# AdaLN transformer block on eight cores: reordering the stage between attention and the feed-forward part

## What was changed

Six edits. (1) The last context rows are transposed directly after the second projection step; SB's sums come after the rows of CB and GB. (2) The five fillers between there and the second norm's transposes are gone. (3) The transposes of the second half of the norm write to bank 1 instead of bank 5, and no longer wait for SB's values to be read. (4) GpSimd makes the lows of four w1 slices at once instead of three; the two of piece 2 then wait for h2_lo (before, everything behind the third waited for xn2). (5) The four lows of piece 3 wait for the first two pieces of masked units. (6) The second gate is copied from its bank by ScalarE, behind its copy of the rank products, instead of by VectorE.

```diff
-        BANK_CT, BANKS_O, BANKS_LN2, BANK_R = 7, [0, 2], [4, 5], 7
+        BANK_CT, BANKS_O, BANKS_LN2, BANK_R = 7, [0, 2], [4, 1], 7
...
-        EARLY_LOWS = 3
...
             for i, (n, k) in enumerate(SPLIT_W1):
                 pool.wait_ge(s_w1h, i + 1)
-                if i == EARLY_LOWS:
-
-                    pool.wait_ge(s_xn, len(NORM_DVE) + 2)
+                if i == SPLIT_W1.index((2, 2)):
+
+                    pool.wait_ge(s_h2l, 2)
+                elif i == SPLIT_W1.index((3, 0)):
+
+                    pool.wait_ge(s_hid, 2)
                 pool.tensor_tensor(w1_lo[n][:, k, :], w1[n][:, k, :], w1_hi(n, k).bitcast(F32), ALU.subtract
                                    ).then_inc(s_w1l, 1)
...
             act.activation(r_parts[:, :], ps[:, BANK_R, 0:ROWS], ACT.Copy).then_inc(s_rh, 1)
+            act.wait_ge(s_modsum, DONE[GB])
+            act.activation(gate_bc[:, 1, :], ps[:, BANKS_MOD[STEPS[GB]], :], ACT.Copy).then_inc(s_modout, 1)
...
-                elif LATER[t - KB] == GB:
-                    last = dve.tensor_copy(gate_bc[:, 1, :], src)
...
-            read_mod(STEPS[GB])
-
...
+            dve.wait_ge(s_modout, DONE[GB])
             g = gate_bc[:, 1, :]
...
             project(1)
-            mod_sums(STEPS[SB])
             transpose_context_rows(3)
             project(2)
             project(3)
             mod_rows(STEPS[CB])
             mod_rows(STEPS[GB])
-            keep_warm(3, BANK_WARM)
+            mod_sums(STEPS[SB])
             mod_sums(STEPS[CB])
-            keep_warm(2, BANK_WARM)
 
             for half in range(2):
                 pe.wait_ge(s_xn, len(NORM_DVE) + 1 + half)
-                if half == 1:
-
-                    pe.wait_ge(s_modout, DONE[SB])
```

## What the kernel has to compute

```python
mod = (silu(c) @ wmod).reshape(2, 6, 1, 512)          # c: 2 x 512, wmod: 512 x 3072
sa, ca, ga, sb, cb, gb = (mod[:, i] for i in range(6))
ga, gb = (sign(g) * maximum(abs(g), 0.25) for g in (ga, gb))   # sign(0) = +1
h = layernorm(x) * (1 + ca) + sa                      # x: 2 x 512 x 512
x = x + ga * (causal_attention(h; 32 heads of 16, rope) @ out_w + out_b)
h = layernorm(x) * (1 + cb) + sb
# feed-forward: 1792 units in 56 blocks of 32; only the unit whose low-rank
# score (h @ c1.T @ c2.T, rank 16) is the largest of its block counts
units = relu(h @ w1.T) * (first_argmax_of_block(h @ c1.T @ c2.T))
x = x + gb * (units @ w2t)
```

## Baseline

| | before |
|---|---|
| median of 3 runs | 117.72 us (117.21 to 117.81) |
| profiled execution, its own time | 117.14 us |
| its span, slowest core | 115.3 us (cores 113.8 to 115.3) |
| TensorE busy | 107.8 us (94%) |
| VectorE busy | 76.8 us (67%) |
| ScalarE busy | 64.4 us (56%) |
| GpSimd busy | 69.1 us (60%) |
| chain that ended last | TensorE 46%, DMA 12%, DMA queue 11%, VectorE 10%, ScalarE 8%, GpSimd 6% |

### Profiler output for the unedited kernel

The page is one execution under the profiler, slowest core; times in us unless marked ns, Lnnn a source line. Parts: engine busy times, 40 slices in busy tenths (PEclk is TensorE's granted clock), DMA queues, the critical chain, the costliest instruction groups (busy, mean ns, idle before and its releaser), DMA issues.

```text
span 115.3 us, 2327 instructions; the slowest of 8 cores (113.8 to 115.3 us)
## 1 busy us (share of the span) xinstructions
PE 107.8 (94%) x865; PEld 77.0 (67%) x865; DVE 76.8 (67%) x193; ACT 64.4 (56%) x113; POOL 69.1 (60%) x64
## 2 busy tenths in 40 slices
PE   6998999999997899989999999999999999999990
PEld 2443775868894786666556677877656667989870
DVE  2849618999455964599978892453659999960032
ACT  4604786750696979996799998990750002203000
POOL 7959226594899889547699999995089400000000
PEclk9999999999999999999999999999999999999999
DMA  3999999999999799999574648499000000000011
GB/s 56 156 291 292 308 340 307 274 240 315 239 252 274 182 237 382 323 296 322 214 227 156 204 168 266 151 330 344 12 3 0 0 0 0 0 6 0 0 46 46
DMA packets 13783, 20.92 MB, mean 181 GB/s; under 512 B 2070, under 2 KB 5398, under 8 KB 13772
## 3 DMA queue, kind: packets, MB, share of 16 engines
q1 hardware_dynamic: 13616, 20.63, 59.8%
q10 hardware_dynamic: 156, 0.14, 0.5%
HBM read 20.51 MB, written 0.26 MB: 180 GB/s over the span
## 4 chain that ended last, share of the span: by engine, by line
PE 46%; DMA 12%; SPq 11%; DVE 10%; ACT 8%; POOL 6%; issue 4%; DVEq 0%; POOLq 0%
DMA wq_raw<-in_qkv_w 12%; PE ps L1579 11%; PE ps L1395 5%; PE ps L1327 4%; SPq L407 4%; PE ps L1361 4%; PE ps L1429 3%; PE ps L1541 3%; ACT wm L639 3%; POOL rot L531 3%; SPq L401 2%; DVE h_lo L1054 2%; SPq L425 2%; ACT kc L689 2%; PE ps L384 2%
## 5 line engine op out<-in xcount | busy, mean ns | idle before, releaser
L525 POOL TENSOR_TENSOR wq_lo<-wq_raw,wq_hi 128x512 fp32r<-128x512 f32 x10 | 14.5, 1453 | 8.7 <-ACT wq_hi L644 8.7
L382 PE MATMUL ps<-wq_hi,h_lo 128*128 128x512 f32 x36 | 15.6, 432 | 0.1
L384 PE MATMUL ps<-wq_hi,h_hi 128*128 128x512 f32 x36 | 14.2, 394 | 0.0
L383 PE MATMUL ps<-wq_lo,h_hi 128*128 128x512 f32 x36 | 14.1, 391 | 0.0
L1243 PE MATMUL ps<-twos 128*128 128x512 f32 (+2 forms) x32 | 12.4, 538 | 1.1 <-DVE twos L821 1.1
L1579 PE MATMUL ps<-w,hid_t 128*128 128x256 f32 x56 | 12.4, 379 | 0.0
L743 ACT ACTIVATE probs<-ps 128x512 f32<-128x512 f32 (+1 forms) x16 | 11.0, 703 | 1.2 <-PE ps L1373 1.0
L1579 PEld LDWEIGHTS ps<-w,hid_t 128*128 128x128 f32 x56 | 10.5, 190 | 1.3
L1243 PEld LDWEIGHTS ps<-twos 128*128 128x128 f32 x32 | 6.1, 221 | 7.7 <-issue 6.4
L972 DVE CUSTOM_DVE_ANT_0 masked<-ps,mask_late 128x512 bf16<-128x512 f32 x16 | 10.7, 688 | 0.6 <-PE ps L1327 0.5
L594 POOL TENSOR_TENSOR w_lo<-w,w_hi_later 128x512 fp32r<-128x512 f32 (+1 forms) x8 | 8.1, 1044 | 4.4 <-DVE xn L1041 4.4
(11 more groups left out here) (158 smaller groups left out, 246.9 us busy)
## 6 DMA issues: line engine op xcount, KB each, us to landing
wm<-in_wmod SPq DMA_DIRECT2D x4, 1024.0 KB, 10.3
w<-in_w1t SPq DMA_DIRECT2D x3, 1024.0 KB, 11.8
w<-in_w2t SPq DMA_DIRECT2D x3, 1024.0 KB, 7.8
wm<-in_wmod SPq DMA_DIRECT2D x4, 512.0 KB, 9.8
wq_raw<-in_qkv_w SPq DMA_DIRECT2D x2, 1024.0 KB, 13.0
xk<-in_x_keys SPq DMA_DIRECT2D x4, 256.0 KB, 6.0
wq_raw<-in_qkv_w SPq DMA_DIRECT2D x4, 256.0 KB, 9.7
ow<-in_out_w SPq DMA_DIRECT2D x1, 1024.0 KB, 14.4
```

Of the source, the lines that this page charges most:

```text
L382: eng.matmul(out_ap, l_lo, r_hi, start=k == 0, stop=False, skip_group_check=True)
L383: eng.matmul(out_ap, l_hi, r_lo, start=False, stop=False, skip_group_check=True)
L384: mm = eng.matmul(out_ap, l_hi, r_hi, start=False, stop=k == len(lhs) - 1, skip_group_check=True)
L525: pool.tensor_tensor(wq_lo[:, n, k, :], wq_raw[:, n, k, :], wq_hi[:, n, k, :].bitcast(F32), ALU.subtract).then_inc(s_wql_pool, 1)
```

## Forecast, written ahead of the run

The prediction took TensorE's row of work as the bound, provided the row norm was ready in time. Its sum was 1.42 - 0.15 + 0.1 - 0.2, some 1.2 us, giving 116.5 us, range 115.8 to 117.2 with 8 in 10.

## Measured

New time over old: 0.987, so faster.

| | before | after |
|---|---|---|
| first comparison, medians of 4 runs | 117.77 us | 115.77 us |
| ratio, first comparison | | 0.987, interval 0.9836 to 0.9905 |
| second comparison, medians | 117.37 us | 116.09 us |
| ratio, second comparison | | 0.9897, interval 0.9864 to 0.9929 |
| span, slowest core of the profiled execution | 115.3 us | 113.7 us |

Some executions of every kernel are slower, with a lower granted clock on some cores: the ratios and their intervals leave these out, the medians of the second comparison do not, and the profile of the kernel with the fillers put back is of one, so that only its stage is read. The first comparison gave 2.0 us, the second 0.0103 x 117.37 = 1.2 us.

A forecast was written before the change was run, and what follows sets the result against it.

The forecast's parts named there:

- as was thought most likely: Whole kernel: faster was given a chance of 0.80, same 0.15, slower 0.05.
- TensorE sets the pace: Stage of the change: TensorE, busy nearly without a gap, is the limit, so work leaving its row counts.
- their full 1.42 us: Five fillers ahead of the norm's transposes: 0.87 and 0.55 us in the chain leave TensorE, 1.42 us together.
- a wait of 0.15 us: At the norm's transposes: TensorE may wait 0.1 to 0.2 us for the norm's second half; 0.15 in the sum.
- only 0.1 us of that shows: h_lo: VectorE's chain shortens by 1.3 us, but TensorE had other work beside it, so 0.1 us gained.
- The fourth early low: GpSimd's fourth early w1 low runs beside VectorE's residual add and statistics: perhaps 0.2 us lost.
- TensorE's way to the norm's transposes: Without fillers TensorE reaches the norm's transposes at about 82.9 instead of 84.3 us: about 1.25 us gained.
- h_lo: VectorE's two subtractions for h_lo: 0.9 us instead of 2.25 with GpSimd held back until they are done.
- The last four lows: GpSimd's w1 lows of the last piece, behind the second masked units: last ready at 97.4, needed at about 97.6 us.
- The danger that the prediction named: Late lows come after TensorE wants them, each subtraction stalling it: 1.5 to 2 us lost, 118.1 us; slower 0.05.
- The gate's copy: The gate's copy leaves VectorE, which has slack later; no term in the sum.

The follow-up runs named there:

- second comparison: The kernel after, unchanged, timed again beside the kernel before: ratio 0.9897 (0.9864 to 0.9929), stage 35.21 to 35.23 us.

## Afterwards

### Why the prediction was right, and where it was wrong

**What made the kernel faster.** Between the attention and the block scores (the rank products from which the block maxima are taken) two rows of work run side by side, and the later one counts. One is TensorE's own work. The other goes over VectorE: last context rows, projection, row norm (xn2), h_lo (the low part of the modulated rows, h2_lo in the text on the kernel), the low part of the rank products. Before the change the first needed about 11.9 us from the transposes of the third contexts (read where it runs without a wait, in the kernel after with the fillers put back: 11.92), the second 7.46 + 4.70 = 12.16 us. The change shortens both: the fillers' removal takes TensorE's row to 10.75 us, the earlier transpose of the last context rows takes xn2 from 7.46 to 6.63 us, and the hold of GpSimd lets h_lo take 0.76 instead of 2.25 us. Together the block scores come 12.16 - 10.75 = 1.41 us earlier. Behind them 0.24 us are given back, and 1.17 us remain, on every core. The 4.70 us from xn2 to the block scores were set by GpSimd's w1 lows, which start with xn2: each of VectorE's two subtractions for h_lo ended 0.28 us behind the end of one of GpSimd's, however early it began. With GpSimd held, 3.86 us were enough (read with SB's sums put back ahead of the last context rows, where TensorE waits for xn2). So the second row needs an estimated 6.63 + 3.86 = 10.49 us after the change, and TensorE's, with 10.75, is now the later one.

That the parts need each other is shown by the runs. With the fillers taken out of the kernel before and nothing else changed, the ratio was 0.9999 and the stage 0.03 us longer. With the fillers put back into the kernel after, and all else kept, the stage was 36.38 us, the same as before. With SB's sums put back ahead of the last context rows the kernel after lost 0.56 us of its 1.17, with GpSimd's old waits 0.34 us (0.58 ahead of the scores, less the 0.24 behind them). The later of the two rows gives the start of the block scores in every one of these kernels: 12.17 us without the fillers (7.47 + 4.70), 11.92 with them put back, 11.33 with GpSimd's old waits (6.63 + 4.70).

**The total.** About 1.2 us was forecast, 116.5 us. The stage gave 1.17 us, the two comparisons 2.0 and 1.2 us. The first time of after, 115.77 us, is 0.03 us below the lower end of the range (115.8 to 117.2 us), the second, 116.09 us, well within it. Nothing shows the excess of the first to be the change's: the stage was as long in both profiles of the changed kernel, where it starts varied by up to 1.5 us from core to core, and in the second comparison the mean span of a core fell by 1.17 us, as the stage did. The kernel is faster clear of the noise, as was thought most likely, but by 1.0 to 1.3% only. That the sum fits the 1.17 us to the hundredth is luck, as the next paragraph shows: its terms were off by up to 0.5 us and cancelled.

**The steps that failed: "TensorE sets the pace", and that of h_lo's shortening "only 0.1 us of that shows".** The prediction took TensorE for the limit since it was busy for 4.33 of 4.35 us between 84.05 and 88.4 us, and priced the fillers at their full 1.42 us less a wait of 0.15 us. But the chain of waits of the kernel before passes over h_lo for 2.25 us, and that was the row that set the time: taking only the five fillers out of TensorE moved the end by nothing. TensorE did stand in that stretch, though its matmuls look busy: its last two products ahead of the block scores began 1.13 us before them (87.35 and 88.48), and 0.84 us after the change (85.86 and 86.70). Ahead of the block scores the fillers' removal and the earlier norm together, without the hold, were worth 12.16 - 11.33 = 0.83 us where 1.27 was forecast, and the hold on top of them 0.58 us where 0.1 was. The fourth early low cost nothing where 0.2 was set down, and the late lows 0.24 us where nothing was. So 0.83 + 0.58 - 0.24 = 1.17 us met a forecast of 1.42 - 0.15 + 0.1 - 0.2 = 1.17 us. On the busy share, the Trainium skill (Perfetto Trace Analysis, Identifying the Most-Contended Engine) says that the busy share of matmuls is not a good measure of how close a kernel is to the roofline, the peak that the hardware allows, since matmuls are pipelined, and names the busy share of the weight loads as one of two to use instead. This case agrees that busy matmuls prove little, as 4.33 of 4.35 us hid the wait. The weight loads were busy for 2.31 of these 4.35 us, and for 2.35 of 4.11 us in the same stretch after the change, where TensorE did set the pace, so here the chain of waits told the two kernels apart and that share hardly did.

**TensorE's way to the norm's transposes.** Forecast: fillers of 1.42 us leave, 0.15 us comes back as a wait for the norm, about 1.25 us remain. Measured: from the third contexts' transposes to those of the norm 7.82 us before and 6.67 after, 1.15 us. The size is nearly right. The wait is not what took the rest: TensorE did not wait for xn2, but the sums of SB and CB, now directly behind each other, took 1.88 us in the chain instead of 0.79 us each. Why is open.

**h_lo.** Forecast 0.9 us when GpSimd is held, measured 0.76. The cause, GpSimd's w1 lows at the same time, is shown: with GpSimd's old waits and everything else changed h_lo took 2.54 us.

**The early low beside the residual add.** Forecast: perhaps 0.2 us lost. Measured: none. xn2 ended 6.63 us after the third contexts' transposes with four early lows and with three, and the two adds took 0.79 us in either kernel.

**The last four lows.** Forecast: ready at 97.4, needed at 97.6 us, which is 21.07 and 21.27 us behind the third contexts' transposes of the profile of before (76.33 us). Measured behind those of after (75.95 us): ready at 21.31 (97.26 us), needed at 21.10 (about 97.05 us), so TensorE stood 0.26 us. The lows were ready 0.24 us later than forecast and TensorE came 0.17 us earlier; the margin of 0.2 us was too thin. Each low took 0.75 us in the mean, 0.73 was forecast. With their wait for the masked units taken out, the stage was 34.98 us, 0.24 us less. The danger that the prediction named, a stall at each of these lows of 1.5 to 2 us in all, came true for one low only.

**The gate's copy.** Forecast: no effect. The block maxima start 0.59 us behind the start of the block scores before (89.07 - 88.48) and 0.55 us after (87.25 - 86.70). The 0.69 us of the copy lay in the time in which VectorE waited for the scores; 0.04 us is left of it. It was not tried by itself.

**The other bank for the norm's transposes, without the wait for SB's values.** Not in the forecast, and not tried by itself. h_lo began 9.00 us behind the third contexts' transposes both in the kernel before without its fillers, which has the old bank and the wait, and in the kernel after with SB's sums in their old place, which has neither. So nothing of this edit shows there.

### What to carry to other kernels

Where an engine is busy without a gap, it need not be the limit: read the chain of waits through the stage, and expect the fillers of a matmul engine to give time back only together with what shortens the chain beside it. When two rows of work meet, price each of them to the meeting point, and give a part of the change the difference of the later ends and not its own duration. A total that comes out right does not show that its terms were: measure them one by one. Where the start of a stage varies from core to core by more than the change is worth, measure from a fixed instruction ahead of the change to one behind it.

### What the runs showed of the hardware

A subtraction on VectorE with both inputs in SBUF (128x256, two of them) took 0.76 us without GpSimd's subtractions beside it, and 2.25, 2.54 and 2.80 us when it began 1.9, 1.65 and 1.4 us behind their start; single ones took 0.42 us alone and up to 1.48 us beside them. In these three kernels with GpSimd beside it h_lo was done 4.18 to 4.19 us behind the start of GpSimd's subtractions, and each of its two subtractions 0.28 us behind the end of one of GpSimd's. One of GpSimd's took 1.45 instead of 1.27 us beside them. VectorE's 16-bit multiplication that writes at_max (second pair), also from SBUF alone, went from 0.61 to 1.52 us. The adds of an input in PSUM and one in SBUF did not slow (0.79 us for two, without GpSimd before the change and beside it after), nor did the block maxima from PSUM (second pair: 1.01 us without GpSimd before, 1.01 us after, most of it beside GpSimd). The Trainium skill (SBUF — State Buffer, Who interferes with whom) puts it so: VectorE's second input from SBUF comes through a read interface that it shares with GpSimd, so that an instruction with two SBUF inputs contends with a GpSimd instruction that reads SBUF, and one with at most one SBUF input, outside the modes that use two ports, does not. The trace agrees with both halves, in the numbers above.

The stage of 36 us took the same time within 0.04 us on all 8 cores and in both profiles of the changed kernel, while its start spread by 1.2 to 1.5 us over the cores. Most of the spread that hid the gain came from ahead of it; behind the start of the last add the trace ran 2.6 us further, on single cores up to 3.7 us. What draws the spread was not tried.
